# A recommendation tower: fewer plain products at the beginning, layer 3 in three parts, nine warm-up products of 128 columns

**Trace summary.** The page is one execution under the profiler, slowest core; times in us unless marked ns, Lnnn a source line. Parts: engine busy times, 40 slices in busy tenths (PEclk is TensorE's granted clock), DMA queues, the critical chain, the costliest instruction groups (busy, mean ns, idle before and its releaser), DMA issues.

```text
span 99.8 us, 2546 instructions
## 1 busy us (share of the span) xinstructions
PE 95.7 (96%) x1025; PEld 83.3 (83%) x1025; DVE 64.1 (64%) x133; ACT 52.6 (53%) x90; POOL 61.3 (61%) x67
## 2 busy tenths in 40 slices
PE   5998999999999999999999999999999999999991
PEld 5943888888888888899989999999999798957980
DVE  2397999999999999996859925223221226675211
ACT  3477499996985995784660352042305304553030
POOL 2678777777787777787777777777777750000000
PEclk9999999999999999999999999999999999999999
DMA  2999979999597599821533121633263310000000
GB/s 39 324 340 402 315 214 330 324 340 343 124 289 297 91 399 376 221 61 54 176 100 95 51 66 48 197 94 87 67 189 102 93 53 15 7 0 0 7 0 1
DMA packets 8749, 15.78 MB, mean 158 GB/s; under 512 B 3881, under 2 KB 4905, under 8 KB 8738
## 3 DMA queue, kind: packets, MB, share of 16 engines
q1 hardware_dynamic: 6365, 10.87, 32.3%
q0 software_dynamic: 1920, 3.94, 14.6%
q10 hardware_dynamic: 453, 0.82, 2.6%
HBM read 14.54 MB, written 1.08 MB: 157 GB/s over the span
## 4 chain that ended last, share of the span: by engine, by line
PE 80%; DMA 11%; SPq 3%; ACT 2%; DVE 1%; issue 1%; ACTq 0%
PE bank_a L374 14%; PE bank_a L376 14%; PE bank_a L416 13%; PE bank_m L458 9%; PE bank_m L374 7%; PE bank_m L376 7%; PE bank_t L393 6%; DMA raws<-in_table 6%; PE bank_m L472 5%; DMA grams<-raws 3%; PE bank_t L481 2%; SPq L260 2%; DMA raws<-grams 2%; PE bank_m L448 2%; PE bank_a L426 1%; ACT table_hi L770 1%
## 5 line engine op out<-in xcount | busy, mean ns | idle before, releaser
L326 POOL DMA_INDIRECT x<-in_table,ids_sb x60 | 60.6, 1009 | 19.5 <-issue 16.8
L605 DVE TENSOR_SCALAR hot_dve<-id_rows,row_id 128x1024 fp32r<-128x1024 int16 (+3 forms) x63 | 32.8, 572 | 4.0 <-DMA id_rows<-in_onehot_ids 2.8
L374 PE MATMUL bank_a<-hot_dve,table_hi 128*128 128x512 f32 x52 | 20.7, 399 | 0.5 <-DVE table_lo L615 0.5
L376 PE MATMUL bank_a<-hot_dve,table_lo 128*128 128x512 f32 x52 | 20.3, 391 | 0.0
L615 DVE TENSOR_TENSOR table_lo<-raws,table_hi 128x512 fp32r<-128x512 f32 (+3 forms) x23 | 15.6, 695 | 1.2 <-ACT table_hi L770 1.0
L770 ACT CAST table_hi<-raws 128x1024 fp32r<-128x1024 f32 (+1 forms) x11 | 12.3, 1114 | 2.7 <-DMA raws<-in_table 2.7
L458 PE MATMUL bank_m<-raws,w1p_sb 128*128 128x128 f32 x96 | 12.6, 277 | 0.3 <-DVE raws L663 0.2
L374 PEld LDWEIGHTS bank_a<-hot_dve,table_hi 128*128 128x128 f32 x52 | 9.8, 188 | 3.2 <-issue 1.3
L458 PEld LDWEIGHTS bank_m<-raws,w1p_sb 128*128 128x128 f32 x96 | 11.5, 192 | 0.7 <-DVE raws L663 0.4
L374 PE MATMUL bank_m<-hot_dve,table_hi 128*128 128x384 f32 (+2 forms) x35 | 11.8, 346 | 0.0
L376 PEld LDWEIGHTS bank_a<-hot_dve,table_lo 128*128 128x128 f32 x52 | 9.8, 188 | 1.9
(11 more groups left out here) (58 smaller groups left out, 107.3 us busy)
## 6 DMA issues: line engine op xcount, KB each, us to landing
raws<-in_table SPq DMA_DIRECT2D x8, 512.0 KB, 5.2
raws<-in_table SPq DMA_DIRECT2D x3, 640.0 KB, 4.4
x<-in_table,ids_sb POOLq DMA_INDIRECT x60, 3.7
id_rows<-in_onehot_ids SPq DMA_DIRECT2D x3, 256.0 KB, 7.0
w1p_sb<-in_w_pairs SPq DMA_DIRECT2D x1, 768.0 KB
grams<-raws ACTq DMA_DIRECT2D x6, 87.8 KB
grams<-raws SPq DMA_DIRECT2D x6, 87.8 KB
whole<-in_table SPq DMA_DIRECT2D x2, 256.0 KB, 4.7
```

Of the source, the lines that this page charges most:

```text
L326: pool.indirect_dma_start(x[t % 2][:, s - min(K_OF[t % 2::2]), :], None, tables[f][:, :], bass.IndirectOffsetOnAxis(ap=ids_sb[:, t, f:f + ...
L374: pe.matmul(to, table_hi[(k - 1) % TABLE_RING][:, cols], hot[:, i * width:(i + 1) * width], start=(c == 0), stop=False)
L376: mm = pe.matmul(to, table_lo[(k - 1) % TABLE_RING][:, cols], hot[:, i * width:(i + 1) * width], start=False, stop=(c == CHUNKS[u] - 1))
L605: dve.tensor_scalar(hot_dve[n % RING_DVE][:, 0:width], id_rows[u][:, :], row_id[CHUNKS[u]][:, c:c + 1], None, ALU.is_equal).then_inc(hot_d ...
```

**Timings so far.**

| | before |
|---|---|
| median of 3 runs | 101.57 us (101.06 to 101.59) |
| profiled execution, its own time | 101.53 us |
| its span in the profile | 99.8 us |
| busy PE / DVE / ACT / POOL | 95.7 / 64.1 / 52.6 / 61.3 us |
| granted TensorE clock | 1.0 |

**Reference program.**

```python
def reference(r_dense_x, ids, tbl_0, ..., tbl_25, W_top1, b_top1, W_top2, b_top2, W_top3):
    def _L0_rec_ref(sparse_x, dense_x):
        F = 26
        _TRIU_I, _TRIU_J = np.triu_indices(F + 1, k=1)
        combined = jnp.concatenate([sparse_x, dense_x[:, None, :]], axis=1)
        interact = jnp.einsum('bfd,bgd->bfg', combined, combined)
        return interact[:, _TRIU_I, _TRIU_J]
    e = jnp.stack([tbl_0[ids[:, 0]], ..., tbl_25[ids[:, 25]]], axis=1)
    z = _L0_rec_ref(e, r_dense_x)
    z = z.reshape(z.shape[0], -1)
    h = jnp.concatenate([z, r_dense_x], axis=1)
    h = jnp.maximum(h @ W_top1 + b_top1, 0.0)
    h = jnp.maximum(h @ W_top2 + b_top2, 0.0)
    y = h @ W_top3
    return y
```

**Modification.** Only two chunks of table 0 are plain (`PLAIN`); its other six are rounded and split. Table 1 is loaded in two halves with a semaphore each and rounded in two halves, between ScalarE's distance and its one-hot row, and the split products of table 1 for chunks 2 to 5 come before those of table 0. VectorE makes three hots, not five, before the first residual. Layer 3 is in three parts: tile 0, tiles 1 and 2, tile 3; the first comes before layer 1 of tile 2. VectorE, not ScalarE, moves the last turned row, and the gram buffer is cleared earlier. Two of the four dense products of tile 3 now stand behind the turned pairs, not one. Nine warm-up products of 128 columns replace eighteen of 64.

```diff
--- before.py
+++ after.py
@@ -38,9 +38,10 @@
 
 SPLITS = [1, 0] + list(range(2, TABLES))
 RAWS, TABLE_RING, RING_DVE, RING_ACT = 3, 5, 6, 2
-WARM_UP = 18
-
-HALF = CHUNKS[0] // 2 * DIM
+WARM_UP = 9
+
+PLAIN = 2
+HALF = CHUNKS[1] // 2 * DIM
 GROUP = 4
 S = 4
 R = P // S
@@ -70,6 +71,8 @@
 PLACES = START[NI]
 assert PLACES <= P and all(h >= J * i + J - 1 for i, h in enumerate(HEIGHTS))
 BANK = 512
+
+Y_PARTS = [(0, 1), (1, LAST), (LAST, TILES)]
 
 
 def pair_places():
@@ -154,6 +157,7 @@
         id_rows_loaded = [sem(f"id_rows_loaded{u}") for u in range(len(UNITS))]
         table_loaded = [sem(f"table_loaded{k}") for k in range(TABLES)]
         rest_loaded = sem("rest_loaded")
+        half_loaded = sem("half_loaded")
         weights_loaded = sem("weights_loaded")
         landed = [{s: sem(f"landed{b}_{s}") for s in range(min(K_OF[b::2]), SLOTS)} for b in range(2)]
         ones_ready = sem("ones_ready")
@@ -164,6 +168,7 @@
         hi_ready = sem("hi_ready")
         lo_ready = sem("lo_ready")
         half_ready = sem("half_ready")
+        half_rounded = sem("half_rounded")
         distance_ready = sem("distance_ready")
         hot_dve_ready, hot_act_ready = sem("hot_dve_ready"), sem("hot_act_ready")
         hot_dve_used, hot_act_used = sem("hot_dve_used"), sem("hot_act_used")
@@ -197,7 +202,7 @@
 
         def table_rows(k):
 
-            return whole[:, HALF:] if k == 0 else raw[(k - 1) % RAWS][:, 0:chunks_of[k] * DIM]
+            return whole[:, PLAIN * DIM:] if k == 0 else raw[(k - 1) % RAWS][:, 0:chunks_of[k] * DIM]
 
         def looked_up_bank(u):
 
@@ -208,6 +213,11 @@
         def layer_2_bank(t, m):
 
             return bank_a[:, 0, 0:P] if t == LAST and m == 1 else bank_m[:, m, 0:P]
+
+        def layer_3_bank(part):
+
+            first, after = Y_PARTS[part]
+            return (bank_a if part == 0 else bank_t)[0:1, part // 2, 0:(after - first) * P]
 
         def moved_for(t):
             return FRONT if t == 0 else sum(moves_of[u] for u in range(len(UNITS)) if UNITS[u][1] <= t)
@@ -227,7 +237,7 @@
         group_count = [sum(len(groups(i)) for i in range(t)) for t in range(TILES + 1)]
 
         def group_by_dve(n):
-            return n >= group_count[1] and n % 2 == 0
+            return n >= group_count[1] and n % 2 == 0 or n == group_count[TILES] - 1
 
         def groups_moved(n):
 
@@ -271,9 +281,11 @@
 
             first_rows = tables[LOOKED_UP[0]].rearrange("(p c) d -> p (c d)", c=chunks_of[0])
             sp.dma_start(ids_sb[:, :, :], ids_tiles).then_inc(ids_loaded, 16)
-            sp.dma_start(whole[:, 0:HALF], first_rows[:, 0:HALF]).then_inc(table_loaded[0], 16)
-            load_table(1)
-            sp.dma_start(whole[:, HALF:], first_rows[:, HALF:]).then_inc(rest_loaded, 16)
+            sp.dma_start(whole[:, 0:PLAIN * DIM], first_rows[:, 0:PLAIN * DIM]).then_inc(table_loaded[0], 16)
+            second_rows = tables[LOOKED_UP[1]].rearrange("(p c) d -> p (c d)", c=chunks_of[1])
+            sp.dma_start(raw[0][:, 0:HALF], second_rows[:, 0:HALF]).then_inc(half_loaded, 16)
+            sp.dma_start(raw[0][:, HALF:2 * HALF], second_rows[:, HALF:]).then_inc(table_loaded[1], 16)
+            sp.dma_start(whole[:, PLAIN * DIM:], first_rows[:, PLAIN * DIM:]).then_inc(rest_loaded, 16)
             load_table(2)
             load_id_rows(sp, 1)
             load_table(3)
@@ -303,7 +315,7 @@
                 store_grams(sp, t, (0, 1))
                 load_pairs(sp, t, reversed(range(NI)) if t < LAST - 1 else reversed(BY_SP))
 
-            sp.wait_ge(y_done, 2)
+            sp.wait_ge(y_done, len(Y_PARTS))
             sp.dma_start(out.rearrange("b o -> o b"), y_row[:, :]).then_inc(stored, 16)
             sp.wait_ge(stored, 16)
 
@@ -332,11 +344,12 @@
             def warm_up():
                 pe.wait_ge(ones_ready, 1)
                 for _ in range(WARM_UP):
-                    pe.matmul(bank_m[0:P // 2, 0, 0:P // 2], ones[:, 0:P // 2], ones[:, 0:P // 2], start=True, stop=True)
-
-            def look_up(u, chunks, which=None):
+                    pe.matmul(bank_m[:, 0, 0:P], ones[:, :], ones[:, :], start=True, stop=True)
+
+            def look_up(u, chunks, which=None, reader=None):
 
                 fs, first = UNITS[u]
+                reader = len(fs) - 1 if reader is None else reader
                 width = unit_width(u)
                 for c in chunks:
                     by_act = c in BY_ACT[u]
@@ -357,13 +370,13 @@
                         if c == 0 and i == 0 and u >= FRONT:
 
                             pe.wait_ge(embedded, sum(moves_of[:max(FRONT, u - 1)]))
-                        if k == 0 and c < CHUNKS[0] // 2:
+                        if k == 0 and c < PLAIN:
                             if c == 0:
                                 pe.wait_ge(table_loaded[0], 16)
                             mm = pe.matmul(to, whole[:, c * DIM:(c + 1) * DIM], hot.bitcast(F32)[:, i * width:(i + 1) * width],
                                            start=(c == 0), stop=False)
                             continue
-                        begin = 0 if k > 0 else CHUNKS[0] // 2
+                        begin = 0 if k > 0 else PLAIN
                         if k == 1 and c == 0:
 
                             pe.wait_ge(half_ready, 1)
@@ -375,7 +388,7 @@
                                   start=(c == 0), stop=False)
                         mm = pe.matmul(to, table_lo[(k - 1) % TABLE_RING][:, cols], hot[:, i * width:(i + 1) * width],
                                        start=False, stop=(c == CHUNKS[u] - 1))
-                    if i == len(fs) - 1:
+                    if i == reader:
                         mm.then_inc(hot_act_used if by_act else hot_dve_used, 1)
 
             def turn_groups(t, gs):
@@ -403,6 +416,8 @@
                 pe.wait_ge(dense_placed, 1)
                 if t == LAST:
                     pe.wait_ge(pads_ready, 1)
+
+                    pe.wait_ge(y_done, 1)
                 if t > 0:
 
                     pe.wait_ge(gram_dve, MOVED[t])
@@ -474,11 +489,11 @@
                 if n == C1 - 1:
                     mm.then_inc(h2_ready, 1)
 
-            def layer_3(first, after):
-                n = (after - first) * P
+            def layer_3(part):
+                first, after = Y_PARTS[part]
                 for m in range(C2):
                     pe.wait_ge((h2_dve, h2_act)[m], after)
-                    mm = pe.matmul(bank_t[0:1, int(first > 0), 0:n], w3_sb[:, m:m + 1], h2[:, m, first:after, :],
+                    mm = pe.matmul(layer_3_bank(part), w3_sb[:, m:m + 1], h2[:, m, first:after, :],
                                    start=(m == 0), stop=(m == C2 - 1))
                 mm.then_inc(y_ready, 1)
 
@@ -490,9 +505,11 @@
 
             warm_up()
             pe.wait_ge(const_ready, 1 + len(row_id))
-            look_up(0, range(0, 4), 0)
-            look_up(0, range(0, 4), 1)
-            look_up(0, range(4, CHUNKS[0]))
+            look_up(0, range(0, PLAIN), 0)
+            look_up(0, range(0, PLAIN), 1)
+            look_up(0, range(PLAIN, 6), 1, 0)
+            look_up(0, range(PLAIN, 6), 0, 0)
+            look_up(0, range(6, CHUNKS[0]))
             turn_groups(0, range(0, 1))
             look_up(1, range(0, 4))
             turn_groups(0, range(1, 2))
@@ -528,6 +545,7 @@
             for n in range(C1):
                 layer_1_dense(2, n)
             turn_groups(3, range(1, 3))
+            layer_3(0)
             layer_1(2, False)
             turn_groups(3, range(3, 4))
             layer_2(2, 0)
@@ -535,18 +553,19 @@
             layer_2(2, 1)
 
             grams(3)
-            layer_3(0, LAST)
+            layer_3(1)
             fold()
-            for n in range(C1 - 1):
+            for n in range(C1 // 2):
                 layer_1_dense(3, n)
             turn_pairs()
-            layer_1_dense(3, C1 - 1)
+            for n in range(C1 // 2, C1):
+                layer_1_dense(3, n)
             layer_1(3, False)
             for half in range(2):
                 for m in range(C2):
                     for n in range(C1 // 2 * half, C1 // 2 * (half + 1)):
                         layer_2_part(3, m, n)
-            layer_3(LAST, TILES)
+            layer_3(2)
 
         def move_groups(eng, eng_copy, done, t, gs):
             for g in gs:
@@ -611,7 +630,10 @@
                 width = source.shape[1]
                 cols = slice(width * part // parts, width * (part + 1) // parts)
 
-                dve.wait_ge(hi_ready, n + 1)
+                if k == 1 and part == 0:
+                    dve.wait_ge(half_rounded, 1)
+                else:
+                    dve.wait_ge(hi_ready, n + 1)
                 rest = dve.tensor_tensor(table_lo[(k - 1) % TABLE_RING][:, cols], source[:, cols],
                                          table_hi[(k - 1) % TABLE_RING].bitcast(F32)[:, cols], ALU.subtract)
                 if part == parts - 1:
@@ -652,11 +674,11 @@
                 dve.wait_ge(h2_ready, 2 * t + 1)
```

(40 more changed lines are left out.)

**After the run.** Change in run time: +0.49%.

| | before | changed |
|---|---|---|
| median | 101.58 us | 101.89 us |
| ratio to before, 95% interval | | 1.0049 (1.0028 to 1.007) |
| profiled execution: its time, its span | 101.53, 99.8 us | 102.14, 100.3 us |
| busy PE / DVE / ACT / POOL | 95.7 / 64.1 / 52.6 / 61.3 us | 95.4 / 65.4 / 52.5 / 61.2 us |

A forecast was written before the change was run, and what follows sets the result against it. The prediction took TensorE, busy 96% of the span, to bound the kernel, with VectorE close behind at the beginning. Its terms, -0.1 -0.55 +0.25 = -0.4 us, gave 101.2 us, range 100.6 to 101.7.

The forecast's parts named there:

- 0.1 us off for the beginning: Beginning: TensorE saves about 0.8 us on plain products, but waits for unit 1's hot, leaving about 0.1 us.
- VectorE's list: Beginning, first residual to unit 1's first hot: 7.5 us from about 6.75, ending at 14.25, where it ended before.
- the saving: Beginning: about 0.8 us less TensorE work, as two of table 0's plain chunks become split.
- the first half of table 1: Beginning: rounded by about 6.7 us instead of 8.34, as 384 KB fewer stand before it.
- The forecast's own warning: Beginning: table 1's first half lands only at 7 us, VectorE's list ends 0.5 us later, time 101.7 us, no faster.
- 384 KB fewer in front of table 1's first half: Loads at the beginning: fewer bytes ahead let that half be rounded by about 6.7 us instead of 8.34.
- The first: End, layer 3 in front of the fold: without tile 0 a third of 1.45 us goes, 0.45 us saved.
- The second: End, after the fold begins: moving one dense product behind the turned pairs gives 0.1 us more.
- The third: Before layer 1 of tile 2: of the 0.45 us of tile 0's part, about 0.25 lengthens the path.
- Its upper end: Whole kernel: 101.7 us, no faster, if table 1's first half lands at 7 us and VectorE's list ends 0.5 us later.

The follow-up runs named there:

- the beginning alone: Kernel before with the change's loads, roundings, VectorE's first list and unit 0 lookups, old end and old warm-up: ratio to before 1.0036 (1.0004 to 1.0068).
- the end alone: Kernel before with layer 3 in three parts, VectorE moving the last row, earlier gram clearing, two dense products behind the pairs: ratio 0.9975 (0.9944 to 1.0006).
- layer 3 put back: Changed kernel with layer 3 of tiles 0 to 2 again in one piece between last grams and fold: ratio to the kernel before 1.0021 (0.9979 to 1.0063).

**Why the prediction was wrong.**

**The main cause.** The forecast took 0.1 us off for the beginning. The kernel before with the new beginning alone was 0.36% slower (1.0036, 1.0004 to 1.0068), about 0.37 us. The change takes work from TensorE where TensorE's data come no sooner. In the kernel before, TensorE came to unit 1 of the lookups at 15.13 us, and VectorE had just made the first hot for it (14.21 to 14.96). After the change TensorE was busy 9.28 us from 5 to 15.5 us instead of 9.95, and idle as much longer; but that hot began at 14.72, TensorE stood 0.27 us for it, and unit 1 began at 15.59, 0.46 us later. Of these, 0.36 were left at tile 2's grams. With four plain chunks put back into the changed kernel, 0.8 us more for TensorE, the ratio to the kernel before was 1.0028 (0.9994 to 1.0062), against 1.0049 for the change.

**The step that failed: VectorE's list.** The forecast had VectorE's list, from the first residual to unit 1's first hot, take 7.5 us and end at 14.25. It took 8.11 us (6.61 to 14.72). Of the 0.6 us that were missing, 0.41 are a wait that the forecast had at nothing: the rounding of table 0 now stands on ScalarE behind a one-hot row, and this behind the second half of table 1, which landed at 7.35. That VectorE takes the saving was right, and the first half of table 1 was rounded by 6.58 us as forecast (6.7). The forecast's own warning, a list that ends 0.5 us later, came true, by this wait and not, as the warning had it, by a late first half.

**The load behind the list.** A shorter list alone gives nothing back, because the landing of table 3 is hardly earlier. In the changed kernel table 3's rounding ended at 13.33 and VectorE came to that table's residual at 13.47, without a wait. With the 0.94 us of table 0's residual left out of the list, VectorE stood 1.11 us for table 3's rounding, and the ratio was 1.0041 (1.0007 to 1.0076). With table 0's rounding put ahead of the one-hot row, ScalarE waited for the load until 9.02, and it was 1.0051. In six of ten profiles VectorE waited 0.17 to 1.11 us for table 3's rounding; in the other four, the changed kernel and the beginning alone among them, the rows show no such wait. The forecast read the order of the engines' work and left out when the loads land, though the kernel before already shows ScalarE idle 1.36 us for table 3. One way out was not run: unit 1's first product is of table 2, and it waits for table 3 only because VectorE's list has table 3's residual, 1.32 us, in front of unit 1's first hot.

**The loads.** The forecast took it that 384 KB fewer in front of table 1's first half bring only good. But the bytes are the same in sum, and in smaller pieces fewer had moved by 6 us. The Trainium skill, DMA: Bandwidth & Descriptors, in Rules for kernel authors, asks for 1 MiB or more in a transfer for the highest bandwidth. This case's traces agree in direction with pieces of 128 to 512 KB: 1.23 and 1.24 MB had moved by 6 us in the two profiles with the loads as before, 1.01 to 1.12 MB in the eight with table 1's load cut. Whether that makes the later tables late is not settled. With only table 1's load cut in two the ratio was 1.0026 (0.9994 to 1.0058), and with the changed loads table 3's rounding began at 11.80, 11.88 and 11.90 us in three profiles and at 12.26 to 12.93 in three others, against 11.92 and 12.00 with the loads as before.

**The end.** Forecast: 0.45 us saved before the fold, 0.1 by moving a dense product, 0.25 paid before layer 1 of tile 2, so 0.30 gained. The kernel before with the new end alone measured 0.9975 (0.9944 to 1.0006), 0.25 us faster, with no gain at all still possible. That agrees with the sum, but not with its parts, so it is in part luck. The first was right: last grams to fold took 4.51 us instead of 4.93. The second was nothing: fold to the last part of layer 3 took 7.64 us before and after, because the turning of the pairs waited for ScalarE's copies instead (0.21 us in the changed kernel). The third was larger in the one profile of the end alone: tile 0's part of layer 3 stood on TensorE's path without any wait to hide it, and the stretch from tile 2's grams to its layer 1 was 0.38 us longer than before, 0.62 longer than with the beginning alone. By that profile the 0.42 us were moved and not gained; but its run was 0.61 us above the kernel's median, and the times lean to a gain.

**The sum in the profile.** The last part of layer 3 starts 0.57 us later after the change (97.56, not 96.99): +0.36 to tile 2's grams, +0.64 from there to its layer 1, -0.42 before the fold, rounding apart. So in this execution more is lost behind the beginning than in it. The 0.64 hold a store of tile 2's grams of 3.91 us instead of 3.27.

**What stays open.** The two halves measured alone make 1.0011 together, the change 1.0049; their intervals overlap. In the profiles that hold the beginning together with most or all of the end, the stretch from tile 2's grams to its layer 1 is 11.87 to 12.46 us; with one half or none it is 11.11 to 11.73. In the five of them where the store stands in the chain of waits it took 3.81 to 4.32 us, also where layer 3 had been put back; in the kernel before, whole or with table 1's load cut, it took 3.27. In a sixth, with the old warm-up, TensorE waited for a gathered row instead. So a late start is not the whole loss: in three profiles of variants of the changed kernel (old warm-up, the shorter list, layer 3 put back) unit 1 began at 14.90 to 15.00, earlier than before, and still these runs took 101.96 to 102.66 us, with that stretch 0.89 to 1.11 us longer than before. Why the store is longer there was not found, and nothing was tried that takes it off the path.

**The range.** Its upper end, 101.7 us, stood for a list that ends 0.5 us later and nothing else. The list did end 0.51 us later than before (14.72, not 14.21); in the changed kernel's profile the longer transfer came on top, and the median was 101.89.

**What to carry to other kernels.**

Before work is taken from the busiest engine at the start of a kernel, look how long the things that its next stage waits for have been ready when it gets there: it can gain no more than the shortest of these leads, here 0.17 us (a hot made by 14.96, TensorE there at 15.13). Then add up the other engines' lists with the waits in them, and see when each load lands that a list waits for: a list that is made shorter may only uncover the load behind it. Work that is moved off the end gains only what the place where it goes can hide: look there for idle time of that engine in the trace, and take it as no more than the wait shown by the products themselves. And before a profile is read as the cause, compare its run's own time with the kernel's median.

**What the runs showed of the hardware.**

With one 512 KB load cut into two of 256 KB, the same bytes in all, 1.08 MB had moved by 6 us instead of 1.23. One and the same load's landing moves between executions: the rounding that waits for table 3 began at 11.80 to 12.93 us in six profiles with the same loads. Nine warm-up products of 128 columns took 3.63 to 4.21 us and eighteen of 64 took 3.82 to 4.10, with the granted clock at 1.0 (0.999 in one run): the two warm-ups, equal in columns, take the same time within their spread. A store of 351 KB of grams, in four transfers, landed 3.27 to 4.32 us after its last issue in the same place of the program, in the seven profiles where it stands in the chain of waits.
